# The low part of z as a GpSimd subtraction between SBUF tiles, first steps of both halves in one operation, and new orders of the queues

**Profiler page.** One profiled execution on the slowest core, in us unless ns is written; L12 is line 12 of the kernel. 1 busy time (PEld: TensorE's weight loads), 2 busy tenths in 40 slices (PEclk: granted clock), 3 DMA queues, 4 the chain that ended last, 5 costly groups with the idle time before them and its releaser, 6 DMA issues.

```text
span 109.2 us, 1989 instructions
## 1 busy us (share of the span) xinstructions
PE 90.0 (82%) x675; PEld 76.9 (70%) x675; DVE 90.7 (83%) x140; ACT 83.3 (76%) x155; POOL 71.7 (66%) x118
## 2 busy tenths in 40 slices
PE   0025186796899997999999999999996899999970
PEld 0014166696789885898788798888884788888850
DVE  0367899999999999999999999799969994457830
ACT  4242876899989997999999999699899444778400
POOL 5357893498001868896983598998999559197600
PEclk9999999999999999999999999999999999999999
DMA  2899999500000000000000002002030004000233
GB/s 63 254 362 350 364 392 350 170 0 0 3 6 0 0 6 0 0 0 6 0 0 0 0 6 96 0 0 96 0 102 0 3 32 160 0 6 24 72 102 102
DMA packets 7859, 8.54 MB, mean 78 GB/s; under 512 B 420, under 2 KB 7592, under 8 KB 7848
## 3 DMA queue, kind: packets, MB, share of 16 engines
q1 hardware_dynamic: 7840, 8.39, 23.2%
q10 hardware_dynamic: 8, 0.00, 0.0%
HBM read 6.29 MB, written 2.10 MB: 77 GB/s over the span
## 4 chain that ended last, share of the span: by engine, by line
DVE 40%; PE 18%; POOL 16%; issue 12%; DMA 8%; SPq 4%; POOLq 0%
DVE state L611 11%; PE ps_o L887 11%; POOL act_hi L291 9%; DMA xs<-in_x 8%; PE ps_h L862 7%; DVE numden L620 6%; DVE st L573 5%; DVE quot L630 5%; DVE y_neg L638 4%; POOL root L258 3%; DVE xs L645 2%; POOL z L283 2%; DVE act_lo L658 2%; SPq L214 2%; SPq L211 2%
## 5 line engine op out<-in xcount | busy, mean ns | idle before, releaser
L291 POOL TENSOR_SCALAR act_hi<-act 128x512 f16<-128x512 f32 x28 | 26.6, 950 | 8.3 <-ACT act L429 6.4
L862 PE MATMUL ps_h<-zT_hi,w1T 128*128 128x256 f16 x112 | 25.9, 273 | 0.8 <-DVE zT_lo L653 0.8
L887 PE MATMUL ps_o<-w2T,act_hi 128*128 128x256 bf16 x112 | 26.6, 274 | 0.0
L887 PE MATMUL ps_o<-w2T,act_lo 128*128 128x256 bf16 x112 | 26.5, 275 | 0.0
L862 PE MATMUL ps_h<-zT_lo,w1T 128*128 128x256 f16 x112 | 25.9, 272 | 0.0
L658 DVE SCALAR_TENSOR_TENSOR act_lo<-act,act_hi 128x512 f16<-128x512 f32 x28 | 20.0, 716 | 6.1 <-POOL act_hi L291 6.1
L422 ACT ACTIVATE hq<-ps_h 128x512 int16<-128x512 f32 x32 | 18.8, 593 | 6.8 <-PE ps_h L862 6.3
L429 ACT ACTIVATE act<-hq 128x512 f32<-128x512 int16 x32 | 19.5, 633 | 0.3
L611 DVE TENSOR_TENSOR_SCAN state<-decay_row,ps_wkv 128x512 f32<-128x512 f32 x16 | 19.3, 1208 | 0.0
L573 DVE BATCH_NORM_STATS2 st<-xs 128x6 f32<-128x512 f32 x16 | 11.1, 694 | 7.0 <-DMA xs<-in_x 7.0
L255 POOL TENSOR_SCALAR ve<-st 128x2 f32<-128x2 f32 x16 | 4.5, 280 | 16.4 <-DVE st L573 15.4
(11 more groups left out here) (61 smaller groups left out, 155.5 us busy)
## 6 DMA issues: line engine op xcount, KB each, us to landing
xs<-in_x SPq DMA_DIRECT2D x8, 256.0 KB, 7.1
ev_nat<-in_ctx SPq DMA_DIRECT2D x8, 256.0 KB, 6.4
w_nat<-in_L_ffn_W SPq DMA_DIRECT2D x2, 1024.0 KB, 8.6
out_dram<-xs SPq DMA_DIRECT2D x8, 256.0 KB, 2.1
par_rows<-in_L_xattn_time_decay ACTq DMA_DIRECT2D x1, 1.0 KB
par_rows<-in_L_xattn_time_first ACTq DMA_DIRECT2D x1, 1.0 KB
```

The source lines that it names most:

```text
L291: PL.tensor_scalar(act_hi[:, m % A_BUF, :], act[:, m % A_BUF, :], A_SCALE, 1.0, ALU.mult, ALU.mult).then_inc(hi_ready, 1)
L862: last = PE.matmul(ps_h[:, m % 2, j * GT:(j + 1) * GT], high_words(weights) if split else weights, part[g % 2][:, h * GT:(h + 1) * GT], st ...
L887: last = PE.matmul(ps_o[:, g % 2, i * C:(i + 1) * C], part[:, m % A_BUF, j * GT + i * T:j * GT + (i + 1) * T], weights, start=(f == 0 and ...
```

**Old kernel.**

| | before |
|---|---|
| median of 3 runs | 111.42 us (111.33 to 111.55) |
| the profiled execution's own time | 111.03 us |
| its span | 109.2 us |
| TensorE busy | 90.0 us, 82% |
| VectorE busy | 90.7 us, 83% |
| ScalarE busy | 83.3 us, 76% |
| GpSimd busy | 71.7 us, 66% |

**Reference program.**

```python
def wkv(time_decay, time_first, k, v):          # per batch and channel, over 128 steps
    w, u = -exp(time_decay), time_first
    # the running maximum pp only keeps the exponentials in range
    #   y_t = (sum_past + exp(u + k_t) v_t) / (same with v = 1)
    #   sum = exp(w) * sum + exp(k_t) v_t

def lookup_act(h):
    return gelu(clip(round(h / 0.1), -32768, 32767) * 0.1)

x = x + wkv(time_decay, time_first, layernorm(x), ctx_2048)
x = x + lookup_act(layernorm(x) @ W1.T) @ W2.T
```

**Change tried.** The low part of z is made by GpSimd as zT minus zT_hi, both in SBUF, in place of VectorE's operation on PSUM. In combine, the small operation for the first step of every sequence is taken out; a new operation first_steps does it for both halves at once, with a factor max(past, 1) computed at the start in a new tile `first`. The scan's decay is zero at a first step, so numerator and denominator of that step are its own term times one common factor. The orders of the GpSimd, ScalarE, VectorE and TensorE queues are changed over the whole kernel; the diff is cut to the operations and the first part of each order (the later parts are changed in the same manner).

```diff
         shrink = sb("shrink", [P, CH])
+        first = sb("first", [P, CH])
         keep = sb("keep", [P, UNIT])
...
+            def z_low(g):
+                pool.wait_ge(zT_ready, g + 1)
+                PL.tensor_tensor(zT_lo[g % 2][:], zT[g % 2][:], zT_hi[g % 2][:], ALU.subtract).then_inc(zT_lo_ready, 1)
+
...
             norm1(3)
             times_v(2)
             norm1(4)
+            times_v(3)
             norm1(5)
-            times_v(3)
             times_v(4)
             roots2(0)
             norm2(0)
-            roots2(1)
-            norm2(1)
             norm1(6)
             times_v(5)
             norm1(7)
             times_v(6)
+            roots2(1)
+            norm2(1)
+            z_low(1)
             roots2(2)
             norm2(2)
+            high_part(4)
+            roots2(3)
+            z_low(2)
+            norm2(3)
+            roots2(4)
+            high_part(5)
             times_v(7)
-            roots2(3)
-            high_part(4)
-            norm2(3)
-            high_part(5)
             high_part(6)
-            roots2(4)
+            z_low(3)
+            high_part(7)
             norm2(4)
-            high_part(7)
             high_part(8)
             high_part(9)
             high_part(10)
             roots2(5)
+            z_low(4)
+            high_part(11)
             norm2(5)
-            high_part(11)
             high_part(12)
             high_part(13)
+            roots2(6)
             high_part(14)
+            z_low(5)
             high_part(15)
             high_part(16)
...
             load_parameters()
             to_exp()
+            exp_k(0)
             coefficients()
-            exp_k(0)
             exp_k(1)
+            look_at_weights(0)
             exp_k(2)
             log_den(0, 0)
-            look_at_weights(0)
+            look_at_weights(1)
             reciprocal(0, 0)
             log_den(0, 1)
+            reciprocal(0, 1)
             weights(0)
-            reciprocal(0, 1)
-            look_at_weights(1)
-            log_den(1, 0)
             weights(1)
             exp_k(3)
+            log_den(1, 0)
+            exp_k(4)
+            log_den(1, 1)
...
+
+                V.tensor_scalar(first[:], past[:], 1.0, None, ALU.max).then_inc(decay_ready, 1)
+                v.wait_ge(decay_ready, 3)
 
...
+            def first_steps(g):
+
+                v.wait_ge(wkv_turned, unit(g, CH - 1) + 1)
+                V.tensor_tensor(numden[g % N_BUF][:].rearrange("p h a (b t) -> p h (a b) t", t=T)[:, :, :, 0],
+                                ps_wkv[:].rearrange("p h (n t) -> p h n t", t=T)[:, :, :, 0],
+                                first[:].unsqueeze(2).broadcast_to([P, CH, 2 * GB]), ALU.mult)
+
             def combine(g, h):
-
 
                 v.wait_ge(scanned, unit(g, h) + 1)
                 before, own, to = (steps(i) for i in (
                     state[h][:], wkv_bank(g, h), numden[g % N_BUF][:, h].rearrange("p a n -> p (a n)")))
                 V.scalar_tensor_tensor(out=to[:, :, 1:T], in0=before[:, :, 0:T - 1], scalar=past[:, h:h + 1],
-                                       in1=own[:, :, 1:T], op0=ALU.mult, op1=ALU.add)
-                V.scalar_tensor_tensor(out=to[:, :, 0], in0=before[:, :, 0], scalar=past[:, h:h + 1],
-                                       in1=own[:, :, 0], op0=ALU.mult, op1=ALU.add).then_inc(numden_ready, 1)
+                                       in1=own[:, :, 1:T], op0=ALU.mult, op1=ALU.add).then_inc(numden_ready, 1)
...
-            def z_low(g):
-                v.wait_ge(zT_ready, g + 1)
-                V.scalar_tensor_tensor(out=zT_lo[g % 2][:], in0=ps_z[:], scalar=Z_SCALE, in1=zT_hi[g % 2][:],
-                                       op0=ALU.mult, op1=ALU.subtract).then_inc(zT_lo_ready, 1)
-
...
             statistics1(0)
             signs()
             statistics1(1)
+            statistics1(2)
             decay_rows()
-            statistics1(2)
             statistics1(3)
             scan(0, 0)
+            first_steps(0)
+            scan(0, 1)
             combine(0, 0)
-            scan(0, 1)
             statistics1(4)
             combine(0, 1)
             scan(1, 0)
+            first_steps(1)
+            scan(1, 1)
             combine(1, 0)
-            scan(1, 1)
             products(0)
+            combine(1, 1)
+            divide(0)
             statistics1(5)
-            divide(0)
-            combine(1, 1)
             scan(2, 0)
+            first_steps(2)
             add_attention(0)
             combine(2, 0)
             statistics2(0)
             scan(2, 1)
             statistics1(6)
             combine(2, 1)
+            products(1)
+            first_steps(3)
             scan(3, 0)
-            products(1)
+            divide(1)
+            statistics1(7)
             combine(3, 0)
-            products(2)
-            divide(1)
             scan(3, 1)
             add_attention(1)
+            combine(3, 1)
+            statistics2(1)
+            products(2)
+            scan(4, 0)
+            first_steps(4)
+            judge_weights()
...
             def rest(split):
                 turn_wkv(5, 0)
+                turn_y(2)
+                project(1, split=False)
                 hidden(4, split=split)
+                turn_wkv(5, 1)
                 turn_y(3)
-                turn_wkv(5, 1)
+                hidden(5, split=split)
+                hidden(6, split=split)
+                turn_y(4)
+                turn_z(2)
+                hidden(7, split=split)
                 project(2, split=False)
-                hidden(5, split=split)
                 turn_wkv(6, 0)
-                hidden(6, split=split)
-                turn_z(2)
-                project(3, split=False)
...
             hidden(0, split=False)
+            turn_y(1)
             hidden(1, split=False)
-            turn_y(1)
+            turn_wkv(4, 0)
             hidden(2, split=False)
+            turn_wkv(4, 1)
             ask_weights()
-            turn_wkv(4, 0)
             hidden(3, split=False)
-            turn_wkv(4, 1)
             project(0, split=False)
-            turn_y(2)
             turn_z(1)
-            project(1, split=False)
```

More of the change, by code:

```diff
@@ L327, in _ @@
             roots2(5)
+            z_low(4)
+            high_part(11)
             norm2(5)
-            high_part(11)
             high_part(12)
             high_part(13)
+            roots2(6)
             high_part(14)
+            z_low(5)
             high_part(15)
             high_part(16)
-            roots2(6)
             norm2(6)
@@ L339, in _ @@
             high_part(19)
+            z_low(6)
             high_part(20)
             high_part(21)
+            roots2(7)
             high_part(22)
-            roots2(7)
             norm2(7)
@@ L346, in _ @@
             high_part(24)
+            z_low(7)
             high_part(25)
@@ L433, in _ @@
             to_exp()
+            exp_k(0)
             coefficients()
-            exp_k(0)
             exp_k(1)
+            look_at_weights(0)
             exp_k(2)
             log_den(0, 0)
-            look_at_weights(0)
+            look_at_weights(1)
             reciprocal(0, 0)
             log_den(0, 1)
+            reciprocal(0, 1)
             weights(0)
-            reciprocal(0, 1)
-            look_at_weights(1)
-            log_den(1, 0)
             weights(1)
             exp_k(3)
+            log_den(1, 0)
+            exp_k(4)
+            log_den(1, 1)
             reciprocal(1, 0)
-            exp_k(4)
             look_at_weights(2)
-            log_den(1, 1)
+            reciprocal(1, 1)
             weights(2)
-            reciprocal(1, 1)
+            exp_k(5)
             weights(3)
-            look_at_weights(3)
             log_den(2, 0)
             weights(4)
+            log_den(2, 1)
+            weights(5)
+            copy_z(0)
+            weights(6)
+            weights(7)
+            exp_k(6)
             reciprocal(2, 0)
-            log_den(2, 1)
-            copy_z(0)
-            weights(5)
+            quantise(0)
+            log_den(3, 0)
             reciprocal(2, 1)
[L463 to L466, removed]
+            look_at_weights(3)
             reciprocal(3, 0)
+            quantise(1)
+            log_den(3, 1)
             to_gelu()
             gelu(0)
-            quantise(1)
             gelu(1)
+            to_exp()
+            reciprocal(3, 1)
             quantise(2)
[L473 to L478, removed]
             copy_z(1)
             log_den(4, 0)
-            exp_k(6)
+            quantise(3)
             reciprocal(4, 0)
-            exp_k(7)
             log_den(4, 1)
-            quantise(4)
             reciprocal(4, 1)
             to_gelu()
+            gelu(2)
+            quantise(4)
             gelu(3)
@@ L491, in _ @@
             quantise(6)
+            gelu(5)
             copy_z(2)
-            gelu(5)
             gelu(6)
+            quantise(7)
+            gelu(7)
```

(193 more changed lines are left out.)

**After the run.** Slower: a run takes 1.9% more time than it did.

The changed kernel took 113.3 us, the median of 4 runs (112.82 to 114.42), against 111.38 us (111.15 to 111.55) for the kernel before: a ratio of 1.0189, with a 95% interval of 1.0105 to 1.0272. It is slower by 1.9 us. The forecast was 110.8 us, in a range that ended at 113.0.

What follows compares the result with a forecast made beforehand. The prediction took VectorE, then GpSimd, to bound the kernel where the change acts, with TensorE's last stretch from 86.5 us fixed. It summed 111.4 - 1.0 (head start) + 0.4 (GpSimd load) = 110.8 us, range 109.0 to 113.0 us.

Steps and rivals of the forecast that it cites:

- What bounds the kernel: Waits run through VectorE from 13.9 to about 55 us, mostly GpSimd from 61.4 to about 80, gapless TensorE from 86.5.
- The price of a subtraction: Each of seven subtractions added to GpSimd costs 1.475 us, like its own 128x512 f32 product; about 10 us together.
- What of it reaches the end: Between 70 and 90 us, two or three subtractions add 3 to 4.4 us to GpSimd; only 0.4 us is charged.
- The head start from VectorE: On VectorE's part of the chain, relief saves 1.9 us; half counted as passed on because ScalarE is full: 1.0 us.
- The first steps: Eleven small first steps leave VectorE's part of the chain and about six come back: 0.7 us of head start.
- The other side: GpSimd stays on the chain, three subtractions add 4.4 us against 1.9 us head start: 113.9 us; chance of slower 0.38.

**Why the prediction was wrong.**

The main cause: seven subtractions of 128x512 elements were added to GpSimd, 10.0 us of busy time, and in the stretch from 60 to 90 us GpSimd had no room for them. It was busy there for 27.8 us, against 21.4 us when the low parts of z were put back on VectorE. Its high parts came late, VectorE's low parts and everything behind them in VectorE's order came late, and TensorE got 257 matmuls done in place of 273. With the low parts of z put back on VectorE and all else as changed, the kernel took 111.59 us, level with before (ratio 1.001, interval 0.9966 to 1.0055). With the same and a subtraction on GpSimd that nobody reads, it took 113.47 us (ratio 1.0221, 1.015 to 1.0292), a loss as large as the changed kernel's (1.0189).

Point by point:

- **What bounds the kernel.** The forecast said VectorE up to about 55 us, then GpSimd up to about 80 us, then, from 86.5 us, TensorE. The loss did arise in GpSimd's stretch. Left out was that between 80.6 and 86.5 us the chain of before runs through VectorE again, with the products and the division of the last group in it; the products are on it from 81.2 us there and from 84.5 us in the changed kernel's longest execution, behind a late high part.
- **The price of a subtraction.** Forecast at 1.475 us each, about 10 us; measured 1.424 us and 10.0 us. The mean came out right, but the single ones ran from 1.16 to 2.25 us.
- **What of it reaches the end.** This is the step that failed. The forecast saw that 3 to 4.4 us more on 16.6 of 20 us, 19.6 to 21.0 in sum, would leave GpSimd almost no idle time, and yet charged only 0.4 us, because the new orders and the idle time ahead of 61.4 us were trusted to take the rest. Adding the unread subtraction to the kernel that has all of the change but the move raised the ratio from 1.001 to 1.0221, about 2.4 us, six times the charge. Cutting the changed kernel's subtraction from 512 to 16 columns, all orders and hand-overs kept, took it from 113.3 to 110.8 us, 2.5 us by the medians. By executions of the same mean clock that step is 3.7 to 4.1 us at 1.000 (113.67 against 109.58 and 110.02) and about 1.1 us at 0.984 to 0.985, so its size is known only roughly. The three subtractions that start between 60 and 90 us took 1.16, 1.16 and 1.47 us, 3.8 us in all, and one begun at 59.0 us ran 1.3 us into the stretch. The idle time far ahead of them was of no use, as the high parts cannot run before ScalarE has made their gelu.
- **The head start from VectorE.** Forecast at 1.0 us. The kernel with the 16-column subtraction has VectorE's relief nearly for free and its median is 0.8 us below the one with the low parts on VectorE; its two executions at a mean clock of 1.000 are 1.5 and 2.0 us below the 111.55 us of the kernel before. A gain of the forecast's size fits, on four executions and without an interval. In the changed kernel VectorE's relief was in part eaten up: its low parts of the hidden pieces took 2.2 us more than before.
- **The first steps.** Forecast at 0.7 us on VectorE's chain. Both new operations in the old orders took 116.44 us, the low part of z alone 116.79 us; the executions overlap, and no gain is shown.
- **The new orders.** By themselves, with the first steps, they gain nothing (ratio 1.001 with the low part of z on VectorE). For the kernel with the move they are worth much: with all the old orders and the low part of z on GpSimd the ratio was 1.0421, and with the old orders in the first part alone 1.0398, so they hide a bit over half of the move's cost. The old orders had the subtractions set in at one choice of places; others weren't tried.
- **The other side.** The forecast's way to slower was this very mechanism, with a chance of 0.38, priced at 113.9 us; 113.3 us came. That sum is near in part by luck. It charged the three subtractions in full, 4.4 us, where the load cost about 2.4 us, and set 1.9 us of head start against it.

A tempting wrong reading: the trace after shows the first hidden product 2.5 us later than before, and the end 3.4 us later. But with the low part of z on VectorE and the same orders it starts at 30.1 us, 1.3 us late, and the kernel is level with before. That kernel is still behind at 60 us, with 273 matmuls done against 284, and gets 356 done from 60 to 100 us against 344; the changed kernel has 258 and then only 341. The new orders put TensorE's work later and need that stretch free of gaps, and there the subtractions on GpSimd made gaps.

**What to carry to other kernels.**

Before work moves to an engine with "spare" share, look at the stretch where its products are needed and sum its busy time there with the addition: 24.5 of 30 us plus 3.8 us left 1.7 us, less than the gaps of about 0.08 us between some 34 operations take (2.7 us, an estimate), although the engine was busy for only 66% of the span. An operation that one engine does in 0.68 us and the other in 1.42 us is paid for twice over if the receiver feeds the chain. A dummy operation in the queue, read by nobody, tells the cost of the load from that of the hand-over in one run. New orders that leave the bottleneck engine behind at first are worth what the later stretch can win back, so what they take for granted there has to be kept free.

**What the runs showed of the hardware.**

GpSimd's subtraction of 128x512 took 1.16 us at the best and 2.25 us at the worst, and it was longest beside a VectorE operation on two SBUF tensors. In the kernel with a subtraction of 16 columns, even that one stretched, from 0.22 to 1.30 us, as the view of that tile shows (ns, min/median/max):

```profile
L292 POOL TENSOR_TENSOR zT_lo<-zT,zT_hi x7: 215/219/1305, 42.1 to 92.4; 128x16 f16<-128x16 f32 x7
```

The timelines of GpSimd and of VectorE around the longest one (start us, us):

```profile
57.10 1.30 POOL L292 TENSOR_TENSOR zT_lo<-zT,zT_hi 128x16 f16<-128x16 f32 x1
```

```profile
57.12 1.21 DVE L651 TENSOR_TENSOR quot<-numden,rden 128x1024 f32<-128x1024 f32 x1
58.26 0.70 DVE L674 SCALAR_TENSOR_TENSOR act_lo<-act,act_hi 128x512 f16<-128x512 f32 x1
```

It ends at 58.40 us, just after VectorE's product of two SBUF tensors, which had begun at nearly the same time and ended at 58.33: it looks as if it waited for all of it and did not share. The Trainium skill, "SBUF — State Buffer", section "SBUF: two separate sides", says that VectorE and GpSimd take a shared pair of ports as an exclusive lock for a whole instruction, VectorE when it reads two SBUF tensors, and that whichever starts first gets it. The trace agrees with the waiting (1.30 us beside the product, 0.22 us in four of the other six) but does not show who was first, as GpSimd's record begins 0.02 us before VectorE's. In the changed kernel the 2.25 us subtraction, from 59.01 to 61.26 us, stood beside the same product, and VectorE's next operation stretched in turn, from the 0.70 us above to 1.65:

```profile
60.17 1.65 DVE L671 SCALAR_TENSOR_TENSOR act_lo<-act,act_hi 128x512 f16<-128x512 f32 x1
```

In the kernel before, the subtraction on VectorE took 0.67 to 0.69 us every time; it had one operand in PSUM. So the move exchanged an operation of constant length for one that varies and that makes VectorE's others longer. How much of the loss is this stretching and how much the bare length wasn't separated; the unread subtraction read SBUF as well.

TensorE's clock dropped in the trace after, in the slices of 28 to 34 us, and isn't the main cause. The page shows 6 and 7 tenths there. From 20 to 30 us TensorE was busy for only 5.0 us and stood still four times for 0.9 to 1.5 us, three of them ahead of the drop. Four transposes took 1.11 us there and 0.60 us later, so it was at the lower of its two levels, 1.2 GHz. But the kernel with the low part of z on VectorE shows a mean granted clock of 0.83 between 20 and 30 us in its windows and is level with before, and of the changed kernel's own executions one with a mean clock of 1.000 took 113.67 us and one with 0.985 took 112.82 us. The clock does go with the spread of some kernels: with the 16-column subtraction the two executions at 1.000 took 109.58 and 110.02 us and the two at 0.984 took 111.58 and 111.90. At a mean clock of 1.000 the changed kernel is still over 2 us slower than any execution of the four of before.
